# Graph attention with its weights formed transposed, in units of 452 nodes and three heads

**Profile.** How to read it: one execution, slowest core, us unless ns; L and a number is a source line. 1 busy time by engine, 2 the same in 40 slices (tenths; PEclk the granted TensorE clock), 3 DMA queues, 4 the chain that set the end, 5 groups by cost and what they waited for, 6 DMA issues and landing times. The chain is left out here.

```text
span 1441.5 us, 23832 instructions
## 1 busy us (share of the span) xinstructions
PE 1301.6 (90%) x8006; PEld 1129.3 (78%) x8006; DVE 1118.7 (78%) x1871; ACT 773.2 (54%) x1284; POOL 382.1 (27%) x120
## 2 busy tenths in 40 slices
PE   5799999389999999999999999999869999759995
PEld 5788888378888888888888888888758888737884
DVE  5566666699999999999999999999546666665666
ACT  2566666346656665666656666665333332235664
POOL 1000000244444444444444444443000000030323
PEclk9999999689999999999999999999979999979998
DMA  6244445111111111111111111111251110020001
GB/s 224 99 166 170 175 175 183 62 40 41 49 45 44 44 44 44 44 44 44 44 44 44 44 44 44 44 44 45 77 190 45 44 44 22 1 74 0 15 29 37
DMA packets 24586, 97.49 MB, mean 68 GB/s; under 512 B 3170, under 2 KB 11106, under 8 KB 18914
## 3 DMA queue, kind: packets, MB, share of 16 engines
q10 hardware_dynamic: 10560, 66.53, 12.8%
q1 hardware_dynamic: 10370, 19.44, 4.0%
q0 software_dynamic: 3616, 11.01, 2.3%
HBM read 85.44 MB, written 11.53 MB: 67 GB/s over the span
## 5 line engine op out<-in xcount | busy, mean ns | idle before, releaser
L1166 PE MATMUL a_psO<-h_mov,a_wt_hi 128*128 128x512 f32 x1344 | 515.8, 417 | 36.9 <-DVE a_wt_lo L1042 36.9
L811 POOL TENSOR_TENSOR a_w<-a_w,a_ring 128x2816 f32<-128x2816 f32 x41 | 294.7, 7188 | 402.8 <-ACT a_w L857 402.8
L1167 PE MATMUL a_psO<-h_mov,a_wt_lo 128*128 128x256 f32 x1344 | 376.4, 280 | 0.0
L864 ACT CAST a_wt_hi<-a_psW 128x512 fp32r<-128x512 f32 (+1 forms) x384 | 210.8, 549 | 295.0 <-PE a_psW L1151 294.6
L1166 PEld LDWEIGHTS a_psO<-h_mov,a_wt_hi 128*128 128x128 f32 x1344 | 253.8, 189 | 87.0 <-DVE a_wt_lo L1042 42.1
L1042 DVE TENSOR_TENSOR a_wt_lo<-a_psW,a_wt_hi 128x512 fp32r<-128x512 f32 (+1 forms) x384 | 234.1, 618 | 35.6 <-ACT a_wt_hi L864 33.7
L1167 PEld LDWEIGHTS a_psO<-h_mov,a_wt_lo 128*128 128x128 f32 x1344 | 255.2, 190 | 0.0
L1151 PE MATMUL a_psW<-ident,a_w 128*128 128x128 f32 x1408 | 218.0, 274 | 13.5 <-DVE a_w L1126 13.5
L985 DVE CUSTOM_DVE_ANT_0 a_w<-mask,logit 128x1408 f32<-128x1408 bf16 x126 | 206.8, 1643 | 0.0
L1151 PEld LDWEIGHTS a_psW<-ident,a_w 128*128 128x128 f32 x1408 | 169.8, 141 | 28.7 <-DVE a_w L1126 13.6
L853 ACT ACTIVATE a_w<-a_w,a_nmx 128x1408 f32<-128x1408 f32 (+1 forms) x128 | 183.8, 1436 | 11.2 <-DVE a_nmx L1019 11.2
(11 more groups left out here) (241 smaller groups left out, 2183.0 us busy)
## 6 DMA issues: line engine op xcount, KB each, us to landing
a_ring<-in_adj_t ACTq DMA_DIRECT2D x20, 1408.0 KB, 5.9
a_ring<-in_adj_n ACTq DMA_DIRECT2D x20, 1408.0 KB, 5.9
a_ring<-in_gru_w SPq DMA_DIRECT2D x4, 768.0 KB, 5.8
a_ring<-in_adj_t SPq DMA_DIRECT2D x2, 1408.0 KB, 6.5
normedT_scratch<-n_hT POOLq DMA_DIRECT2D x11, 256.0 KB, 2.5
a_ring<-in_adj_n SPq DMA_DIRECT2D x2, 1408.0 KB, 6.4
r_x<-in_x_tiles SPq DMA_DIRECT2D x1, 2816.0 KB, 11.3
supportT_scratch<-s_sT POOLq DMA_DIRECT2D x21, 128.0 KB, 2.2
```

The lines of the kernel that those rows point to most:

```text
L811: pool.tensor_tensor(w, w, a_ring[:, k // HEADS], ALU.mult).then_inc(w_pool, 1)
L864: act.copy(wt_hi[:, (k * NG + gi) % WR, 0:n], psW[:, (k * NG + gi) % TR, 0:n]).then_inc(hi_done, 1)
L1166: pe.matmul(psO[:, k % 2, :], wt_hi[:, slot, c], h_mov[:, j, :], start=(j == 0), stop=False)
L1167: last = pe.matmul(psO[:, k % 2, 0:D], wt_lo[:, slot, c], h_mov[:, j, 0:D], start=False, stop=False)
```

**Timings so far.**

| what | value |
|---|---|
| median of 3 runs | 1443.28 us (1440.35 to 1443.71) |
| span of the profiled execution | 1441.5 us, granted TensorE clock 0.968 of full |
| TensorE busy | 1301.6 us (90%), 8,006 matmuls |
| VectorE busy | 1118.7 us (78%) |
| ScalarE busy | 773.2 us (54%) |
| GpSimd busy | 382.1 us (27%) |
| mask and logits with maximum, L985, 128x1408 | 126 at 1643 ns |
| row mask, L520, 128x2816 | 1626 ns |
| transposes of weights, L1151, 128x128 | 1,408 records |

**Computes.**

```python
def _gat_head(h, node_adj, edge_adj, W, a):
    hW = h @ W
    hp = (node_adj > 0).astype(hW.dtype) @ hW
    hm = (node_adj < 0).astype(hW.dtype) @ hW
    e_plus = jax.nn.leaky_relu(jnp.concatenate([hp, hm], axis=1) @ a, ALPHA)[:, 0]
    e_minus = jax.nn.leaky_relu(jnp.concatenate([hm, hp], axis=1) @ a, ALPHA)[:, 0]
    att = jnp.where(edge_adj > 0, e_plus[None, :], NEG_INF)
    att = jnp.where(edge_adj < 0, e_minus[None, :], att)
    att = jax.nn.softmax(att, axis=1)
    return att * edge_adj @ hW
# three heads are summed; the diagonal of adj is removed first
node_support = node_adj_norm @ h
edge_output = _gru_cell(node_support, h, edge_Wih, edge_Whh, edge_bih, edge_bhh)
node_output = _gru_cell(edge_support / HEADS, h, node_Wih, node_Whh, node_bih, node_bhh)
```

**Change tried.** The weights are formed with the neighbour on the partitions and the node on the columns, so that no transpose is needed. A unit of work is 452 nodes (6 chunks) by one block of 128 neighbours (22), for all three heads at once. The row maxima are still found with the nodes on partitions, for four row blocks ahead of each chunk; they are shifted by 18, stored to DRAM and read back as a row spread over all partitions. A sigmoid of logit plus shifted maximum stands in for the exponential, and its sum gives the denominator. Ten of the 22 neighbour blocks are multiplied in plain float32; the others are split as before. The old stage stays in the program behind a branch for negative entries.

```diff
+CW = 452
+NCK = 6
+TG = 4
+SHIFT = 18.0
+FULL = range(1, NT - 2, 2)
...
-                act.copy(logit[:, :, bass.ds(t * P, P)],
-                         psB[:, 0:HEADS * P].rearrange("p (c n) -> p c n", c=HEADS)).then_inc(bcast_done, 1)
+                act.mul(logit[:, :, bass.ds(t * P, P)],
+                        psB[:, 0:HEADS * P].rearrange("p (c n) -> p c n", c=HEADS), -1.0).then_inc(bcast_done, 1)
...
+                dve.tensor_copy(ecol[:, bass.ds(t, 1)].rearrange("p o c -> p (o c)"), e1[:])
...
+    WS = 4
+    SS = 2
+    AS = 4
+    LATE = 2
+    UNITS = NCK * NT
+    ITEMS = UNITS + KD * NCK
+    def unit_no(c, j):
+        return NT * c + j + KD * (c if j >= LATE else max(c - 1, 0))
+    def scaled_no(c, d):
+        return (unit_no(c + 1, LATE) - KD if c + 1 < NCK else ITEMS - KD) + d
+    split_items = sorted([unit_no(c, j) for c in range(NCK) for j in range(NT) if j not in FULL] +
+                         [scaled_no(c, d) for c in range(NCK) for d in range(KD)])
+    split_no = {s: q for q, s in enumerate(split_items)}
...
+    def tiles_of(c):
+        return range(TG * c, min(TG * (c + 1), NT))
+    def maxima_at(c, j):
+        step = 4 if c == 0 else 5
+        for q, t in enumerate(tiles_of(c + 1)):
+            for hd, at in enumerate((0, 1, 3) if c == 0 else (0, 2, 4)):
+                if j == step * q + at:
+                    return t, hd
+        return None
...
+        def w_slot_free(eng, s):
+            if s >= WS:
+                if s - WS in split_no:
+                    eng.wait_ge(lo_done, split_no[s - WS] + 1)
+                else:
+                    eng.wait_ge(mm_done, s - WS + 1)
...
+            def load_adj(n):
+                if n >= UNITS:
+                    return
+                if n >= AS:
+                    sp.wait_ge(w_done, unit_no((n - AS) // NT, (n - AS) % NT) + 1)
+                sp.dma_start(adj[:, n % AS], adj_f[n // NT, n % NT]).then_inc(adj_here[n % AS], 16)
...
+            def store_maxima(t):
+                sp.wait_ge(shifted, HEADS * (t + 1))
+                if t:
+                    sp.wait_ge(nm_out, 16 * t)
+                sp.dma_start(nm_dram[:, t * P:(t + 1) * P].rearrange("h p o -> p h o"),
+                             nms[:, t].rearrange("p (h o) -> p h o", o=1),
+                             allow_slow_non_contiguous=True).then_inc(nm_out, 16)
+            def load_maxima(c):
+                sp.wait_ge(nm_out, 16 * (tiles_of(c)[-1] + 1))
+                if c >= 2:
+                    sp.wait_ge(e_done, NT * (c - 1))
+                sp.dma_start(nm_row[c % 2], nm_dram[:, CW * c:CW * (c + 1)].rearrange("h n o -> o h n").to_broadcast(
+                    [P, HEADS, CW])).then_inc(nm_row_here[c % 2], 16)
+            def store_scales(c):
+                ts = tiles_of(c)
+                sp.wait_ge(rs_done, c + 1)
+                if c:
+                    sp.wait_ge(rs_out, 16 * HEADS * c)
+                for hd in range(HEADS):
+                    sp.dma_start(rs_dram[hd, P * ts[0]:P * (ts[-1] + 1)].rearrange("(t p) o -> p t o", p=P),
+                                 rs[:, ts[0]:ts[-1] + 1, hd:hd + 1], allow_slow_non_contiguous=True).then_inc(rs_out, 16)
+                    sp.wait_ge(rs_out, 16 * (HEADS * c + hd + 1))
...
+            def sums(t, hd):
+                m = HEADS * t + hd
+                act.wait_ge(shifted, m + 1)
+                act.activation(masked(m), masked(m), ACT.Sigmoid, bias=nms[:, t, hd:hd + 1], scale=-1.0,
+                               accum_out=z[:, t, hd:hd + 1]).then_inc(x_done, 1)
+            def exps(n):
+                c, j = n // NT, n % NT
+                s = unit_no(c, j)
+                w_slot_free(act, s)
+                if j == 0:
+                    act.wait_ge(nm_row_here[c % 2], 16 * (c // 2 + 1))
+                for hd in range(HEADS):
+                    last = act.activation(w[:, s % WS, hd], nm_row[c % 2][:, hd], ACT.Sigmoid, bias=ecol[:, j, hd:hd + 1])
+                last.then_inc(e_done, 1)
+            def high(s):
+                if s not in split_no:
+                    return
+                q = split_no[s]
+                act.wait_ge(w_done, s + 1)
+                if q >= SS:
+                    act.wait_ge(mm_done, split_items[q - SS] + 1)
+                act.copy(w_hi[:, q % SS], w[:, s % WS]).then_inc(hi_done, 1)
...
+            act.wait_ge(x_done, HEADS * TG)
+            act.wait_ge(gw_lo, 1)
+            exps(0)
+            exps(1)
+            for c in range(NCK):
+                for j in range(NT):
+                    if j == LATE and c:
+                        high(scaled_no(c - 1, 0))
+                        high(scaled_no(c - 1, 1))
+                    high(unit_no(c, j))
+                    if NT * c + j + 2 < UNITS:
+                        exps(NT * c + j + 2)
+                    if maxima_at(c, j):
+                        sums(*maxima_at(c, j))
+                    if j == LATE + 3 and c:
+                        result(c - 1)
...
+            def masks(t):
+                dve.wait_ge(an_fixed, t)
+                if t:
+                    dve.wait_ge(m_done, HEADS * t)
+                dve.tensor_scalar(mask[:, 0:N], a_ring[:, 0, 0:N], 0.0, -NEG_INF, ALU.is_equal,
+                                  ALU.mult).then_inc(mask_done, 1)
+            def maxima(t, hd):
+                m = HEADS * t + hd
+                if hd == 0 and t:
+                    masks(t)
+                dve.wait_ge(mask_done, t + 1)
+                before = 2 if m < HEADS * TG else 1
+                if m >= before:
+                    dve.wait_ge(x_done, m - before + 1)
+                dve.memset(carrier[:, m % 2:m % 2 + 1], 0.0)
+                dve.tensor_tensor_reduce(masked(m), mask[:, 0:N], nlogit[:, hd, 0:N], 1.0, 3.0e38,
+                                         ALU.add, ALU.min, nm[:, t, hd:hd + 1]).then_inc(m_done, 1)
+            def scales(c):
+                ts = tiles_of(c)
+                dve.wait_ge(x_done, HEADS * (ts[-1] + 1))
+                r = slice(ts[0], ts[-1] + 1)
+                dve.tensor_scalar(z3[:, r], z[:, r], float(HEADS), None, ALU.mult).then_inc(z3_done, 1)
+                dve.wait_ge(z3_done, c + 1)
+                dve.reciprocal(rs[:, r], z3[:, r]).then_inc(rs_done, 1)
+            def weights(n):
+                c, j = n // NT, n % NT
+                s = unit_no(c, j)
+                dve.wait_ge(e_done, n + 1)
+                dve.wait_ge(adj_here[n % AS], 16 * (n // AS + 1))
+                if n in crossings:
+                    dve.wait_ge(adj_fixed, crossings.index(n) + 1)
+                a = adj[:, n % AS].rearrange("p (o n) -> p o n", o=1).to_broadcast([P, HEADS, CW])
+                dve.tensor_tensor(w[:, s % WS], w[:, s % WS], a, ALU.mult).then_inc(w_done, 1)
+            def scaled(c, d):
+                s = scaled_no(c, d)
+                w_slot_free(dve, s)
+                dve.wait_ge(mm_done, unit_no(c, NT - 1) + 1)
+                dve.wait_ge(rs_row_here, 16 * (c + 1))
+                dve.tensor_tensor(w[:, s % WS], psA[:, HEADS * d:HEADS * (d + 1), 0:CW], rs_row[:],
+                                  ALU.mult).then_inc(w_done, 1)
+            def low(s, tail=False):
+                if s not in split_no:
+                    return
+                q = split_no[s]
+                dve.wait_ge(hi_done, q + 1)
+                if tail:
+                    c3 = slice(2 * CROWS, 3 * CROWS)
+                    dve.tensor_tensor(w_hi[c3, q % SS], w[c3, s % WS], w_hi[c3, q % SS].bitcast(F32),
+                                      ALU.subtract).then_inc(lo_done, 1)
+                else:
+                    dve.tensor_tensor(w_lo[:, q % SS], w[:, s % WS], w_hi[:, q % SS].bitcast(F32),
+                                      ALU.subtract).then_inc(lo_done, 1)
+            for t in tiles_of(0):
+                for hd in range(HEADS):
+                    maxima(t, hd)
+            dve.tensor_tensor(h_full[:],
+                              h_mov[:, FULL.start:FULL.stop:FULL.step, 0:D].bitcast(F32),
+                              h_mov[:, FULL.start:FULL.stop:FULL.step, D:2 * D].bitcast(F32),
+                              ALU.add).then_inc(h_full_done, 1)
+            scales(0)
+            weights(0)
+            for c in range(NCK):
+                for j in range(NT):
+                    n = NT * c + j
+                    if j + 1 == LATE and c:
+                        scaled(c - 1, 0)
+                        low(unit_no(c, j))
+                        scaled(c - 1, 1)
+                        low(scaled_no(c - 1, 0))
+                        weights(n + 1)
+                        low(scaled_no(c - 1, 1))
+                    elif n + 1 < UNITS:
+                        weights(n + 1)
+                        low(unit_no(c, j), j == NT - 1)
+                    if maxima_at(c, j):
+                        maxima(*maxima_at(c, j))
```

(212 more changed lines are left out.)

302 lines of the change are left out of this document (223 added, 79 removed).

**Outcome.** Change in run time: +17.7%.

The changed kernel takes 1696.83 us, the median of 4 runs (1695.19 to 1701.11), against 1443.49 us before: 1.1765 times as long, 95% interval 1.1742 to 1.1787. The forecast was 1,395 us.

A forecast was written before the change was run, and what follows sets the result against it. TensorE and VectorE were taken to bind about evenly; 60 us of start, six units of 105 us (630) and 20 us at the end gave 710 us against 768, so 1,395 us, range 1,350 to 1,445.

The forecast's parts named there:

- The prices: TensorE, products of 452 columns: 0.20 us for float32r, 0.80 us for plain float32, four times the price; one unit 97 us.
- VectorE's forecast 100 us: VectorE's work in one unit: multiplications 33, low parts 20, scalings 3, masks and row maxima 45 us.
- ScalarE's 85 us: ScalarE's work in one unit, at about 1 ns an element, expected to stay near 85 us.
- the overlap: In each unit TensorE and VectorE stay even, TensorE waits some 8 us at the end: 105 us, 630 in all.
- an alternation of VectorE's maxima with the products: In the units, maxima and products alternate rather than overlap: 125 us a unit, kernel near 1,500 us; slower given 0.15.
- The start: Before the first product: four row blocks' maxima, store, reload and first weights leave TensorE idle 60 us, against about 35 before.
- The stage before: The replaced stage of the old kernel, taken to run from about 262 to an estimated 1,030 us, 768 us.

**Why the prediction was wrong.**

The main cause of the 253 us: in the unit's loop the search for the next unit's row maxima became a chain over three engines that each work in order. VectorE finds a maximum, GpSimd shifts it, ScalarE forms the row's sum, and the high part that TensorE's next block needs stands behind that sum in ScalarE's queue. With the maxima, their masks, sums and row loads left out of the loop the kernel took 1463.1 us instead of 1696.8; with every operation kept, but the sums two blocks later in ScalarE's queue and the shift added by VectorE itself, it took 1558.5 us. So 138 us are shown to be order and handover. Where the other 95 us of the maxima's cost lie was not isolated. By the traces of these two runs TensorE waits some 90 us more in the attention with the maxima kept: about 44 at the ends of units, where ScalarE waits for the maxima reread from DRAM and VectorE's maxima stand ahead of the scaling, 19 in the first unit and 27 within the others.

- **The prices were right.** The prediction gave 0.20 us to a float32r product of 452 columns and 0.80 us to a plain float32 one; measured were 0.20 and 0.78. By the Trainium skill, page "FP8 and Floating Point Precision", section "TensorE Precision Notes", true float32 takes four passes through the array; the trace agrees, with 0.78 us against 0.20. VectorE's forecast 100 us for a unit were 99.6 to 100.8, ScalarE's 85 us were 87.
- **The step that failed was the overlap.** The prediction added 8 us of TensorE's waiting at a unit's end to the busiest engine's 97 to 100 us and took 105 us for a unit. It measured 174 to 181 us while VectorE, ScalarE and TensorE were busy 100, 87 and 116 us, so TensorE waited 58 to 67 us. Without the maxima, and with SyncE's three stores of the scales spread over the unit, a unit takes 108 to 110 us: the 105 us come near a unit in which nothing waits in a circle. The prediction named an alternation of VectorE's maxima with the products as the strongest way to a slower kernel, at 125 us a unit and 1,500 us, but never followed one maximum through the queues. From start to start, 3.1 us of maximum, 1.5 of shift, 2.5 of sum, 1.7 of exponentials, 1.6 of high part and 1.5 of low part make the 11.9 us seen for two blocks of 128 neighbours, against 8.3 us of TensorE's work.
- **GpSimd's queue made the chain longer still.** The prediction had no term for it. In the changed kernel a maximum read out by 569.3 us was shifted at 579.8, because a diagonal correction ahead of it in GpSimd's queue waited 21.0 us for a load; ScalarE stood 13.6 us. Moving the shift to VectorE alone took 96 us off, of which 10 lie ahead of the first product.
- **The start was short by 30 us.** The prediction had 60 us without a product ahead of the first unit; 90.6 us passed. The first four row blocks go through the same chain, and between its maxima VectorE waits 24 us in all for sums to free its buffers and for the rows of 1.4 MB.
- **The stage before was longer than said**, by 20 us (it ends near 1,050, not 1,030 us): a small error the other way.
- **SyncE's order of issue was not in the sum.** Its three stores of the scales, each waiting for the one before, keep it from issuing loads for 24 us in the changed kernel (522.8 to 546.8 us), and late loads reach the chain through GpSimd's corrections; in the last unit VectorE stands 15.9 us for an adjacency block. With the maxima gone, spreading the stores took the time from 1463.1 to 1401.1 us. No run spread them with the maxima kept, so what they cost there is open.
- **The clock followed the waits.** The granted clock was 0.80 to 0.81 in the units with twelve maxima and 0.94 in the one without, that is between the two levels of 1.2 and 2.4 GHz: after a long wait the products start at half rate (1.5 us for three instead of 0.8). By the Trainium skill, page "TensorE: Matmul & The Clock Gate", section "Loop structure matters more than you think", the loop's order decides whether the array stays at its fast clock; the trace agrees, as putting the sums two blocks later raised it to 0.82 to 0.83, and the shift moved to VectorE besides to 0.86 to 0.87. Its share was not isolated: small filler products meant to hold the clock made TensorE the limit (1,925 us). By estimate it is 16 us at most of the 70 lost in a unit, as TensorE was busy 114 to 116 us there and 100 us in the last unit.

**What to carry to other kernels.**

Where several engines are each nearly full, the sum of their busy times is no forecast: take one item, write down which instruction of which queue stands behind which, and add the durations around the circle; if it is longer than the busiest engine's share, that is the period. A result that only the next unit needs should be consumed late in every in-order queue, behind what the current unit needs; a second buffer for it may help, which no run here tried. Small stores that wait for one another should not stand in a row ahead of the loads that feed the loop.

**What the runs showed of the hardware.**

- GpSimd's addition of one column (128x1) took 0.19 us when VectorE had no such instruction beside it, 1.45 us (the median) beside a VectorE product of two SBUF operands of 1.57 us, and up to 2.87 us beside the mask-and-logit pass of 2.98 us: in these stretches it ended within 0.1 us of VectorE's instruction. By the Trainium skill, page "SBUF — State Buffer", section "SBUF: two separate sides", VectorE and GpSimd share a port pair that is locked for a whole instruction, and an instruction of VectorE with two SBUF inputs holds it; the trace agrees. On VectorE the same addition took 0.16 us (the median).
- Float32r products of 60 columns, each with its own load of weights, followed one another every 0.154 us (60 in 9.22 us), those of 452 columns every 0.20 us; while such small ones filled the waits, the granted clock was 0.78 although TensorE was busy 198 of 211 us.
- Three stores of 512 single elements, each waiting for the one before, kept SyncE from issuing loads for 24 us in the changed kernel (522.8 to 546.8 us) and for 27 us without the maxima (472 to 499 us).
